# Node stage of a four-layer graph network: two row additions moved from DVE (VectorE) to POOL (GpSimd)

**Trace summary.** One profiled execution on the slowest core, in us unless ns is written; L12 is line 12 of the kernel. 1 busy time (PEld: TensorE's weight loads), 2 busy tenths in 40 slices (PEclk: granted clock), 3 DMA queues, 4 the chain that ended last, 5 costly groups with the idle time before them and its releaser, 6 DMA issues. The chain is left out here.

```text
span 4760.7 us, 51192 instructions
## 1 busy us (share of the span) xinstructions
PE 2902.8 (61%) x11823; PEld 1900.2 (40%) x11823; DVE 3673.1 (77%) x10879; ACT 2503.6 (53%) x5486; POOL 2735.6 (57%) x2493
## 2 busy tenths in 40 slices
PE   5777666767750555645545454577777757655554
PEld 3544444444430233324545443344444434333332
DVE  5999999999997666664656599688788867666665
ACT  3777777777763344452323244355555545444444
POOL 6655544444410567005767677586666617777777
PEclk9888898888875677676777755677777767777776
DMA  5777555555542766533445456222222212222221
GB/s 120 177 175 186 173 176 181 180 179 176 180 150 66 219 178 180 181 111 117 152 128 152 152 171 192 88 71 66 62 66 65 63 46 61 61 64 66 67 67 50
DMA packets 362395, 597.24 MB, mean 125 GB/s; under 512 B 126175, under 2 KB 181348, under 8 KB 362094
## 3 DMA queue, kind: packets, MB, share of 16 engines
q1 hardware_dynamic: 286062, 468.10, 32.5%
q0 software_dynamic: 76032, 125.88, 10.8%
HBM read 311.23 MB, written 286.36 MB: 126 GB/s over the span
## 5 line engine op out<-in xcount | busy, mean ns | idle before, releaser
L1556 POOL DMA_INDIRECT gs_g<-table_xw,slot_idx x588 | 598.4, 1018 | 483.5 <-POOLq L83 305.3
L899 POOL DMA_INDIRECT gs_t<-table_x,slot_idx x392 | 450.5, 1149 | 259.0 <-issue 158.3
L483 POOL DMA_INDIRECT gs<-x,src_idx x200 | 227.8, 1139 | 519.9 <-DMA xd_rows<-gd 431.6
L899 POOL DMA_INDIRECT own_t<-table_x,own_idx x392 | 423.4, 1080 | 119.5 <-issue 119.5
L1594 ACT ACTIVATE hT_g<-u_g 128x512 f32<-128x512 f32 x147 | 92.6, 630 | 485.6 <-DVE u_g L1643 485.6
L1272 POOL DMA_INDIRECT slot_idx<-node_map,src_idx x200 | 234.9, 1175 | 170.2 <-DMA slot_idx<-node_map,src_idx 77.9
L354 PE MATMUL ps<-ident,gs_g 128*128 128x128 f32 x588 | 135.8, 375 | 293.9 <-DMA gs_g<-table_xw,slot_idx 293.9
L1636 DVE TENSOR_TENSOR_SCAN agg_g<-same_seg,agg_g,ps 128x512 f32<-128x512 uint8 x147 | 188.0, 1279 | 157.8 <-PE ps L354 157.7
L471 POOL DMA_INDIRECT node_map<-slot_no,end_idx x200 | 237.0, 1185 | 61.0 <-issue 59.8
L354 PE MATMUL ps<-ident,gs_t 128*128 128x128 f32 x392 | 94.3, 388 | 278.7 <-DMA own_t<-table_x,own_idx 278.7
L483 POOL DMA_INDIRECT gd<-x,dst_idx x200 | 222.8, 1114 | 60.9 <-issue 59.4
(11 more groups left out here) (345 smaller groups left out, 10473.1 us busy)
## 6 DMA issues: line engine op xcount, KB each, us to landing
table_xw<-xw_b SPq DMA_DIRECT2D x147, 512.0 KB, 5.5
table_x<-x_b SPq DMA_DIRECT2D x98, 512.0 KB, 2.6
own_g<-table_xw SPq DMA_DIRECT2D x147, 256.0 KB, 3.7
x_in<-x SPq DMA_DIRECT2D x49, 512.0 KB, 4.6
out<-hf_b SPq DMA_DIRECT2D x49, 512.0 KB, 2.7
table_xw<-xw_g SPq DMA_DIRECT2D x98, 256.0 KB, 2.2
pen_t<-pen_row SPq DMA_DIRECT2D x98, 256.0 KB, 3.7
xd_rows<-gd SPq DMA_DIRECT2D x50, 256.0 KB, 5.3
```

Of the source, the lines that this page charges most:

```text
L483: pool.indirect_dma_start(out=to[k % 3][:, j * D:(j + 1) * D], out_offset=None, in_=x, in_offset=bass.IndirectOffsetOnAxis(ap=of[:, n:n + ...
L899: pool.indirect_dma_start(out=self.B[L % RING][g][:, t * D:(t + 1) * D], out_offset=None, in_=table, in_offset=bass.IndirectOffsetOnAxis(a ...
L1556: pool.indirect_dma_start(out=gs[c % 6][:, j * D:(j + 1) * D], out_offset=None, in_=tables[layer], in_offset=bass.IndirectOffsetOnAxis(ap= ...
```

**Old kernel.**

| | before |
|---|---|
| time, median of 3 runs (lowest to highest) | 4760.36 us (4759.8 to 4764.82) |
| the profiled execution: time, span | 4762.4 us, 4760.7 us |
| busy in the span: PE, DVE, ACT, POOL | 2902.8, 3673.1, 2503.6, 2735.6 us |
| 1000 to 1200 us (node stage): DVE, ACT, PE, POOL busy | 198.79, 150.97, 140.43, 91.71 of 200 us |
| two iterations of the node stage: `hf_b` (L807) starts at | 797.98 and 826.14 us |
| the same, `hd_b` (L799) | 823.34 us |
| the last DVE statistics of `hd_b` in that iteration end at | 826.22 us |
| `xd_rows` store, issue to landing, 800 to 1000 us: min/median/max | 4.0/4.1/6.4 us |

**Reference program.**

```python
x = _layernorm(x + _L0_gnn_ref(x, edge_index, ...))              # attention with self loops, GELU, LN, residual
x = _layernorm(x + _L1_gnn_ref(x, edge_index, ...))              # three graph convolutions, ReLU
x = _layernorm(x + _L2_gnn_ref(x, edge_index, edge_attr_32, ...))
x = _layernorm(x + _L3_gnn_ref(x, edge_index, edge_weight, edge_attr_64, ...))

# the end of layer 2; for a node that no edge points to, the attention sum is zero
    out = out.reshape(n, D) @ Wo + bo
    h = out + residual
    mu = h.mean(-1, keepdims=True)
    var = ((h - mu) ** 2).mean(-1, keepdims=True)
    return (h - mu) / jnp.sqrt(var + 1e-05) * gamma + beta
```

**Change tried.** The two additions of row vectors to `x2` leave DVE: `hd = x2 + bo` (input of the inner norm of layer 2) and `s = x2 + beta2` (the residual, with the norm's offset). POOL makes both, each in two halves of 512 columns: `hd` behind the gathers and ahead of the map writes, `s` behind the map writes. POOL's loop now runs over the iterations of the node stage. DVE waits for each half of `hd` and takes its statistics; the signals `hd` and `w2` count halves.

```diff
--- before.py
+++ after.py
@@ -472,7 +472,7 @@
                                             in_=slot_no[:, t:t + 1], in_offset=None,
                                             bounds_check=NT - 1, oob_is_err=False).then_inc(pool_dma[f"map_written{t % 4}"], 16)
 
-                for k in range(E_CH):
+                def gather_pair(k):
                     if k >= 3:
                         pool.wait_ge(S("xs_ps"), k - 2)
                         pool.wait_ge(S("xd_ps"), k - 2)
@@ -483,8 +483,26 @@
                             pool.indirect_dma_start(out=to[k % 3][:, j * D:(j + 1) * D], out_offset=None, in_=x,
                                                     in_offset=bass.IndirectOffsetOnAxis(ap=of[:, n:n + 1], axis=0),
                                                     bounds_check=NT - 1, oob_is_err=False).then_inc(pool_dma[f"pair{k % 3}"], 16)
-                    for t in range(k * TILES // E_CH, (k + 1) * TILES // E_CH):
-                        write_map(t)
+
+                for t in range(-1, N_CH + 6):
+                    k = t + 1
+                    if edge(k):
+                        gather_pair(k)
+                    q = t - 5
+                    if live(q):
+                        pool.wait_ge(S("x2"), 2 * (q + 1))
+                        if q >= 2:
+                            pool.wait_ge(S("dg"), 8 * (q - 1))
+                        for h in range(2):
+                            nc.gpsimd.tensor_tensor(rows4(half(hd_b[q % 2], h)), rows4(half(x2_b[q % 3], h)), each_row(bo), ALU.add).then_inc(S("hd"), 1)
+                    if edge(k):
+                        for n in range(k * TILES // E_CH, (k + 1) * TILES // E_CH):
+                            write_map(n)
+                    if live(q):
+                        if q >= 2:
+                            pool.wait_ge(S("x3"), 2 * (q - 1))
+                        for h in range(2):
+                            nc.gpsimd.tensor_tensor(rows4(half(s_b[q % 2], h)), rows4(half(x2_b[q % 3], h)), each_row(beta2), ALU.add).then_inc(S("w2"), 1)
                 for k in range(4):
                     pool.wait_ge(pool_dma[f"map_written{k}"], 16 * len(range(k, TILES, 4)))
 
@@ -625,7 +643,7 @@
                         q = t - 5
                         if q >= 3:
                             landed(act, "x2_out", 3, q - 3)
-                            act.wait_ge(S("w2"), q - 2)
+                            act.wait_ge(S("w2"), 2 * (q - 2))
                         for h in range(2):
                             apply(LNC, x2_b[q % 3], lambda k: v_b[q % 2][:, k * D:(k + 1) * D], r, b, h, "x2")
                     if m:
@@ -697,7 +715,7 @@
                     of = raw[(t - 1) % 2].rearrange("p n k s -> p (n k) s")
                     r, b = rs[t % 2].rearrange("p n k -> p (n k)"), nm[t % 2].rearrange("p n k -> p (n k)")
                     n0 = 14 * t
-                    cw, cv, cw2 = t - 1, t - 4, t - 6
+                    cw, cv = t - 1, t - 4
                     for name, back in (("a_st", 1), ("b_st", 2), ("c_st", 5), ("d_st", 6), ("e_st", 7), ("f_st", 8)):
                         if live(t - back):
                             v.wait_ge(S(name), 8 * (t - back + 1))
@@ -766,10 +784,6 @@
                     v.wait_ge(S("batch"), n0 + 13)
                     V.scalar_tensor_tensor(out=r, in0=hx[:], scalar=2.25 * ROOT, in1=half_y[:], op0=ALU.subtract, op1=ALU.mult,
                                            reverse0=True).then_inc(S("batch"), 1)
-                    if live(cw2):
-                        if cw2 >= 2:
-                            v.wait_ge(S("x3"), 2 * (cw2 - 1))
-                        V.tensor_tensor(wide_rows(s_b[cw2 % 2][:]), wide_rows(x2_b[cw2 % 3][:]), row_of_all(beta2), ALU.add).then_inc(S("w2"), 1)
                     v.wait_ge(S("batch"), n0 + 14)
                     V.scalar_tensor_tensor(out=b, in0=sm[:, :, 0], scalar=-0.5, in1=r, op0=ALU.mult, op1=ALU.mult).then_inc(S("scaled"), 1)
 
@@ -795,10 +809,9 @@
                                 stats(LNB, t, blocks(t_b[a % 2]), 0, 8, "b_st")
                     if live(t - 5):
                         q = t - 5
-                        v.wait_ge(S("x2"), 2 * (q + 1))
-                        V.tensor_tensor(wide_rows(hd_b[q % 2][:]), wide_rows(x2_b[q % 3][:]), row_of_all(bo), ALU.add).then_inc(S("hd"), 1)
-                        v.wait_ge(S("hd"), q + 1)
-                        stats(LND, t, blocks(hd_b[q % 2]), 0, 8, "d_st")
+                        for h in range(2):
+                            v.wait_ge(S("hd"), 2 * q + h + 1)
+                            stats(LND, t, blocks(hd_b[q % 2]), 4 * h, 4 * h + 4, "d_st")
                     if live(t - 7):
                         q = t - 7
                         v.wait_ge(S("x3"), 2 * (q + 1))
@@ -812,7 +825,7 @@
                         stats(LNA, t, lambda k: T_G[0][:, k * D:(k + 1) * D], 0, 4, "a_st")
                     if live(t - 6):
                         q = t - 6
-                        v.wait_ge(S("w2"), q + 1)
+                        v.wait_ge(S("w2"), 2 * q + 2)
                         for k in range(8):
                             V.scalar_tensor_tensor(out=blocks(d_b)(k), in0=blocks(hd_b[q % 2])(k), scalar=mean[:, LND, k:k + 1],
                                                    in1=gamma2[:], op0=ALU.subtract, op1=ALU.mult).then_inc(S("dg"), 1)
```

**Forecast.** DVE set the pace before; the prediction then took a two-iteration loop over the store, gathers and `hd` (56.7 us, 28.35 an iteration) to bound it: 8 us lost in 44 iterations plus 22 us for late stores, 4790 us, range 4745 to 4835.

**After the run.** New time over old: 1.0201, so slower.

| | before | changed |
|---|---|---|
| time, median (lowest to highest) | 4760.74 us (4755.44 to 4774.11), 8 runs | 4856.86 us (4843.55 to 4865.89), 8 runs |
| ratio to before, 95% interval | | 1.0201 (1.0185 to 1.0217) |
| profiled span | 4760.7 us | 4860.9 us |
| busy: DVE, POOL | 3673.1, 2735.6 us | 3692.4, 2960.5 us |

The change makes the kernel 96 us slower, where 30 us were forecast and 75 us were the end of the range. DVE gave up two additions and is busy for 19 us more.

A forecast was written before the change was run, and what follows sets the result against it.

The forecast's parts named there:

- DVE bounds the stage, and taking 2.4 us off it would give some 106 us if nothing else bound the loop: Node stage: DVE works 198.8 of 200 us; without both additions 28.2 us an iteration becomes about 25.7, 106 us over 44.
- `hd` behind the gathers closes a loop over two iterations that eats the saving: Batch end over ACT, store, gathers, `hd` to second next batch end: 56.7 us, 28.35 an iteration, 8 us lost in 44.
- the same sum: Two-iteration loop over ACT, store, gathers and `hd`, with `s` back on DVE: 56.7 + 1.2 = 57.9 us, 29.0 an iteration.
- The rest of DVE's iteration to the next batch end, less the removed 1.2 us, 16.9 us.: Last term of the 56.7 us loop: DVE's work after `hd`'s statistics and signal, 16.9 us without the moved addition.
- The late store adds up to 30 us, 22 after a cut for thinner traffic.: At 200 to 400 us `xd_rows` lands in 10.2 us, not 4.1; half the excess enters the period, some fourteen iterations.
- The time could come out at 4745 us if gathers and landing got quicker.: Strongest other side: gathers near 1.0 us each, store landing in 4 us throughout; two-iteration loop closes at 27.8 us, about 4745.

**Why the prediction was wrong.**

**The main cause of the measured loss** is that POOL's two additions for the residual `s` (2.5 us) ran while DVE worked on `d_b`, the scaling by `gamma2`, whose instructions have two tensor inputs in SBUF. In 42 iterations one `d_b` stood still for 2 to 2.7 us (the hold): the 392 `d_b` took 219.4 us instead of 106.6. With the pair held back by one wait, to a stretch where DVE makes statistics, and no other edit, the kernel took 4781.02 us instead of 4856.86. By their ratios to before that is 70 us of the 96. `d_b` gave back 113 us there, and 46 of them went into a longer wait for `hd`.

What is left, 26 us, goes with the place of `hd` behind the gathers. With `hd` alone on POOL the kernel took 4813.08 us behind the gathers and 4753.24 us ahead of them. How the 26 us divide between the loop and the late stores of `xd_rows` was not measured.

By the Trainium skill, GPSIMD Engine Reference, section Specifications, POOL's SBUF interfaces are shared with VectorE, with contention for "DVE instructions in a 2-port perf mode or with two SBUF inputs". The trace agrees: `d_b` reads `hd` and `gamma2` from SBUF and took 3.07 us instead of 0.34 when it overlapped, while DVE statistics with one input took 0.28 us with POOL adding or without.

Point by point:

- *DVE bounds the stage, and taking 2.4 us off it would give some 106 us if nothing else bound the loop.* That DVE bounded it was right. All hung on the condition. With `hd` ahead of the gathers and `s` clear of the two-input instructions the kernel took 4721.80 us, so 39 us of the 106 can be had in that form; DVE then waits for ACT's `x3` and for POOL's `hd`.
- *`hd` behind the gathers closes a loop over two iterations that eats the saving.* The loop runs from a batch end (`nm`, DVE's last small operation for an iteration's norms) over ACT, the store of `xd_rows`, its landing, the gathers and `hd` to the batch end two iterations later. Right, and well sized: 28.35 us an iteration was forecast, and 28.5 us were measured with both additions on POOL and `s` clear of `d_b`. With `hd` alone on POOL, behind the gathers, it was 29.2 us against 29.0 by the same sum, and 60 us came back when `hd` went ahead of the gathers.
- *"The rest of DVE's iteration to the next batch end, less the removed 1.2 us, 16.9 us."* This step failed. It took DVE's instructions at their durations of before, though the change puts 2.5 us of POOL's additions for `s` beside them. In the changed kernel the eight `d_b` of an iteration (at 830 us) took 4.89 us instead of 2.17, so the term is 19.6 us and the loop 59.4 us, 29.7 us an iteration; 30.0 us were measured.
- *The late store adds up to 30 us, 22 after a cut for thinner traffic.* The direction of the cut was right: between 200 and 400 us the store landed in 7.2 us instead of 10.2, and from 600 us on in 4.1 to 4.9. Without the hold on `d_b` the kernel lay 26 us above before by its ratio, where 30 us were forecast for this loop and the store together. The parts agree less well: the loop was put at 8 us, and 28.5 us against 28.2 an iteration is about 15 us in 44, which leaves 11 us for the part that was put at 22.
- *The time could come out at 4745 us if gathers and landing got quicker.* They didn't: the mean gather of `gs` took 1146 ns instead of 1139, and the store landed in 4.6 us in the median from 200 to 1350 us, 4.0 at best.

So the total fits a POOL that adds beside DVE without touching it: 30 us of loss were forecast, and 26 us were measured with the additions for `s` clear of `d_b`. As the two parts were off in opposite ways, that closeness is in part luck.

The trace of before could have told. POOL already adds in a later hop, beside DVE (timeline, start and duration):

```profile
3454.28 1.27 POOL L1752 TENSOR_TENSOR xo_t<-own_t,bo 128x512 f32<-128x512 f32 x1 [2.04 <-DMA ea<-ea]
3454.49 1.60 DVE L935 TENSOR_TENSOR F_t<-pen_t,M_t 128x512 f32<-128x512 f32 x1
3455.51 1.73 POOL L1753 TENSOR_TENSOR w_t<-own_t,beta 128x512 f32<-128x512 f32 x1
3456.13 1.65 DVE L937 TENSOR_TENSOR F_t<-F_t,M_t 128x512 f32<-128x512 f32 x1
```

Two additions of 512 columns with both inputs in SBUF take 1.60 and 1.65 us there; their medians are 0.68 and 0.69 us. POOL's second addition, which begins between them, takes 1.73 us instead of 1.28: it is held too. The view that gave POOL's 1.28 us for the sum had such a DVE row right below it:

```profile
L1753 POOL TENSOR_TENSOR w_t<-own_t,beta x49: 1257/1279/1746, 3063.6 to 3848.0; 128x512 f32<-128x512 f32 x49
L1953 DVE TENSOR_TENSOR F_t<-p_t,w_t x49: 691/692/3105, 3082.5 to 3905.5; 128x512 f32<-128x512 f32 x49
```

A maximum of 3105 ns over a median of 692 is a held instruction: 0.69 less than 3.1 leaves 2.4 us, nearly POOL's two additions.

**What to carry to other kernels.**

In this kernel an addition moved from DVE to POOL cost DVE nothing while DVE made statistics or had an input in PSUM. Beside a two-input SBUF instruction DVE could lose POOL's whole duration, which here (2 x 1.28 us for what DVE did in 1.2 us) is twice the gain. When moving such work, look in the timeline at what DVE does at that time, and pin the place with a wait on DVE's own signal. A place found by counting POOL's instructions (`s` behind one map write instead of four) was 0.5 us off here and hit `hf`, another two-input instruction. And a result that another engine needs soon goes ahead of the long queue of gathers in POOL's program: the same addition cost 60 us more behind them.

**What the runs showed of the hardware.**

- A held DVE instruction counts as busy. DVE's busy time rose by 19 us although two additions left it; the sign is a maximum far above the median of a group, not a wait.
- The hold can last for the whole of POOL's pair. 36 `d_b` took over 3 us instead of 0.34 beside 2.50 us of POOL, and `hf`, recorded from 0.4 us ahead of POOL, took 3.98 us instead of 1.23. The Trainium skill, Trainium Architecture — The Big Picture, section What this means for kernel authors, calls the shared port pair of DVE and GpSimd "an exclusive lock (not a bandwidth split)"; these durations agree.
- Either engine can be the one that stands still. With `s` behind one map write instead of four, POOL's pair met `hf` in nearly every iteration. 21 times `hf` took 3.98 to 4.00 us, and 24 times `hf` kept 1.23 us while POOL's first addition took 1.94 to 2.31 us instead of 1.28.
- POOL's recorded start is not the start of the hold: in the changed kernel the 36 long `d_b` begin 0.41 to 0.42 us ahead of it, and at their usual 0.34 us they would have been over by then. So these traces don't say whether an instruction already under way can be held.
- Not held were DVE's batch statistics (0.28 us in either case) and additions with one input in PSUM and one in SBUF. In the kernel before, the following one overlapped an addition of POOL in 28 of 49 cases, and its longest is 693 ns:

```profile
L934 DVE TENSOR_TENSOR p_t<-ps,M_t x49: 691/692/693, 3041.9 to 3878.4; 128x512 f32<-128x512 f32 x49
```

- Small one-input operations in SBUF can be held too, unlike the statistics: `mean<-sm` with 48 columns overlapped POOL's pair twice in the run with `s` alone on POOL, and took 3154 and 3157 ns instead of 180.
- The store of `xd_rows` landed in 7.8 and 8.0 us (medians, 200 to 1350 us) in the two runs where the last map write was issued about 1 us ahead of it, and in 4.2 to 4.6 us in three kernels where that was 5.1 to 6.4 us ahead (the changed kernel, `hd` alone on POOL behind the gathers, and `s` behind DVE's last `s`). But it took 5.3 us in the kernel before, at 6.2 us ahead, and 6.2 us with `hd` ahead of the gathers, where the next map write follows 0.3 us behind it. That the map writes are the cause was not tried by itself, and stays open.
